# A graph attention layer: transposed nodes kept on chip, and the nodes' half of the update product made earlier

**Trace summary.** How to read it: one execution, slowest core, us unless ns; L and a number is a source line. 1 busy time by engine, 2 the same in 40 slices (tenths; PEclk the granted TensorE clock), 3 DMA queues, 4 the chain that set the end, 5 groups by cost and what they waited for, 6 DMA issues and landing times. The chain is left out here.

```text
span 10111.1 us, 317140 instructions
## 1 busy us (share of the span) xinstructions
PE 7157.4 (71%) x106594; PEld 5762.0 (57%) x106595; DVE 6011.7 (59%) x18492; ACT 3729.0 (37%) x12972; POOL 4714.6 (47%) x6247
## 2 busy tenths in 40 slices
PE   2888866666658849976994997699578798833332
PEld 1555545555547749966993897599434344433332
DVE  6555558888867779987997899699700100011112
ACT  3222216777743326754772675377300000000000
POOL 0777770000016625532551554255267477556665
PEclk9999998888879979988996998799799899855555
DMA  8222225555439949956992997499388899611112
GB/s 328 60 62 62 62 50 171 186 187 187 137 113 310 311 134 260 263 151 162 262 264 55 258 261 194 120 263 263 111 334 335 327 364 366 234 28 18 18 18 18
DMA packets 1841809, 1846.74 MB, mean 183 GB/s; under 512 B 1462965, under 2 KB 1477717, under 8 KB 1796469
## 3 DMA queue, kind: packets, MB, share of 16 engines
q1 hardware_dynamic: 1727618, 1668.62, 53.7%
q0 software_dynamic: 112016, 153.10, 6.0%
q10 hardware_dynamic: 2016, 22.94, 0.6%
HBM read 1481.79 MB, written 360.62 MB: 182 GB/s over the span
## 5 line engine op out<-in xcount | busy, mean ns | idle before, releaser
L1647 POOL TENSOR_TENSOR s_rest<-s_msg 128x196 f32<-128x196 f32 x1488 | 765.1, 514 | 1907.3 <-ACT s_msg L1629 1843.0
L1239 PE MATMUL s_gotd<-m_table_d,s_hot 128*128 x17856 | 1363.4, 205 | 206.2 <-DMA s_hot<-OHT 194.9
L1629 ACT ACTIVATE s_msg<-s_gotd,s_es 128x49 f32<-128x49 f32 x5952 | 1310.4, 304 | 48.4
L1239 PE MATMUL s_gotq<-m_table_s,s_hot 128*128 x17856 | 1280.2, 185 | 6.9 <-issue 6.7
L1239 PEld LDWEIGHTS s_gotd<-m_table_d,s_hot 128*128 128x128 bf16 x17856 | 989.7, 96 | 290.0 <-DMA s_hot<-OHT 196.1
L1909 POOL DMA_INDIRECT REC<-m_sums x800 | 958.8, 1199 | 354.1 <-issue 347.6
L463 POOL DMA_INDIRECT REC<-rec,place x800 | 961.8, 1202 | 260.5 <-issue 227.3
L2188 POOL DMA_INDIRECT l_row<-H,l_rec x816 | 785.4, 963 | 511.7 <-issue 248.1
L1680 DVE TENSOR_REDUCE s_tops<-s_mt 128x512 f32 (+1 forms) x1488 | 1013.5, 681 | 6.7 <-PE s_mt L1590 6.6
L1942 PE MATMUL p_acc<-p_row,p_feats 128*64 128x512 f32 (+1 forms) x4032 | 899.5, 570 | 158.0 <-DMA p_row<-ADJ 155.4
L1239 PEld LDWEIGHTS s_gotq<-m_table_s,s_hot 128*128 128x128 bf16 x17856 | 992.5, 97 | 5.2 <-issue 5.2
(11 more groups left out here) (424 smaller groups left out, 18428.5 us busy)
## 6 DMA issues: line engine op xcount, KB each, us to landing
s_hot<-OHT SPq DMA_DIRECT2D x1488, 384.0 KB
p_row<-ADJ SPq DMA_DIRECT2D x288, 1600.0 KB
s_rec<-REC SPq DMA_DIRECT2D x1488, 98.0 KB
OHT<-a_turned SPq DMA_DIRECT2D x372, 384.0 KB
g_hot<-OHT SPq DMA_DIRECT2D x372, 384.0 KB
ADJ<-a_acc POOLq DMA_DIRECT2D x25, 3200.0 KB
REC<-fill SPq DMA_DIRECT2D x124, 624.0 KB, 10.2
g_rec<-REC SPq DMA_DIRECT2D x372, 108.0 KB
```

The costliest lines, as they stand in the source:

```text
L1239: last = nc.tensor.matmul(out, hot, table[k][:, bass.ds(at, w)], start=(k == 0), stop=(k == 2))
L1629: last = nc.scalar.activation(msg[:, b % KEPT, j], gotd[b % KEPT][:, j, SW:2 * SW], ACT.Copy, scale=es[:, b % 2, j:j + 1])
L1647: nc.gpsimd.tensor_tensor(rest[:, b % KEPT].rearrange("p g w -> p (g w)"), msg[:, b % KEPT].rearrange("p g w -> p (g w)"), upper(msg[:, b ...
```

**Timings so far.**

| | us |
|---|---|
| median of three runs | 10116.11 (10114.59 to 10125.77) |
| the profiled execution's own time | 10112.98 |
| its span in the trace | 10111.1 |
| TensorE (PE) busy in the span | 7157.4 (71%) |
| VectorE (DVE) busy | 6011.7 (59%) |
| ScalarE (ACT) busy | 3729.0 (37%) |
| GpSimd (POOL) busy | 4714.6 (47%) |

**Reference program.**

```python
for i in range(L):                                   # L = 4
    Q = _ln(h @ Wq[i], gq[i], bq[i])
    K = _ln(h @ Wk[i], gk[i], bk[i])
    qi = Q[src]
    kj = K[dst]
    score = (qi * kj).sum(-1) + 0.1 * (edge_attr * qi[:, :RBF]).sum(-1) + logm[dst]
    smax = jax.ops.segment_max(score, src, num_segments=N)
    es = jnp.exp(jnp.minimum(score - smax[src], 20.0))
    denom = jax.ops.segment_sum(es, src, num_segments=N)
    alpha = es / (denom[src] + 1e-10)
    m = h[dst] @ Wm[i]
    aggi = jax.ops.segment_sum(alpha[:, None] * m, src, num_segments=N)
    z = jnp.concatenate([h, aggi], axis=-1) @ Wu[i]  # Wu[i] is 96 x 48
    z = jnp.where(z > 0, z, 0.01 * z)
    h = _ln(h + z, go[i], bo[i])
```

**Patch.**

`hT` is no longer a tile of `attention_tables` and another of `update`, but one tile that is there for all four layers, with a tile `zh` for the nodes' half of the product and a tile `wu` for Wu, which is now loaded in `attention_tables`. The late block of `attention_pass` has 25 products `hT @ Wu[:48]` on TensorE into the PSUM banks that the gathers had used, and ScalarE copies them to `zh`. `update` has no turning of `h`, makes 25 products with Wu in place of 50, and VectorE adds `zh` where it copied.

```diff
@@ attention_tables
-        hT = room.sb("hT", [H, NB * P])
+        hT = mem["hT"]
...
                 sp.dma_start(w[:, H:2 * H], io["L0_gnn_Wk"][layer]).then_inc(s_w, 16)
+                sp.dma_start(mem["wu"][:], io["L0_gnn_Wu"][layer].rearrange("(k p) n -> p k n", p=H)).then_inc(s_w, 16)
                 for k, name in enumerate(("gq", "bq", "gk", "bk")):
                     sp.dma_start(rows[:, k], io["L0_gnn_" + name][layer].partition_broadcast(P)).then_inc(s_w, 16)
...
                 pe.wait_ge(s_copied, QUADS)
-                pe.wait_ge(s_w, 96)
+                pe.wait_ge(s_w, 112)
...
-                dve.wait_ge(s_w, 96)
+                dve.wait_ge(s_w, 112)
@@ attention_pass, the late block
+            @block.tensor
+            def _(pe):
+                for c in range(NB):
+                    last = nc.tensor.matmul(wide[c // SPB][:, (c % SPB) * H:(c % SPB + 1) * H],
+                                            mem["hT"][:, c * P:(c + 1) * P], mem["wu"][:, 0], start=True, stop=True)
+                last.then_inc(s_zh, 1)
+
             @block.scalar
             def _(act):
                 act.wait_ge(s_scale, 1)
                 nc.scalar.activation(scale, scale, ACT.Exp).then_inc(s_exp, 1)
+                act.wait_ge(s_zh, 1)
+                for c in range(3):
+                    n = min(SPB, NB - c * SPB)
+                    nc.scalar.copy(mem["zh"][:, c * SPB:c * SPB + n],
+                                   wide[c][:, 0:n * H].rearrange("p (c w) -> p c w", w=H))
@@ update
-                sp.dma_start(wu[:], io["L0_gnn_Wu"][layer].rearrange("(k p) n -> p k n", p=H)).then_inc(s_w, 16)
...
-                copy_turned(nc, act, hT, H, banks, s_turned, s_copied)
                 copy_turned(nc, act, mT, H, banks, s_turned2, s_copied2)
...
-                turn_nodes(nc, pe, mem["h"], H, banks, s_turned, s_copied, mem["ident"][:])
-                pe.wait_ge(s_copied, QUADS)
                 pe.wait_ge(s_mean, 1)
                 turn_nodes(nc, pe, mean, H, banks, s_turned2, s_copied2, mem["ident"][:])
-                pe.wait_ge(s_w, 32)
+                pe.wait_ge(s_w, 16)
...
-                    nc.tensor.matmul(out, hT[:, c * P:(c + 1) * P], wu[:, 0], start=True, stop=False)
-                    last = nc.tensor.matmul(out, aT[:, c * P:(c + 1) * P], wu[:, 1], start=False, stop=True)
+                    last = nc.tensor.matmul(out, aT[:, c * P:(c + 1) * P], mem["wu"][:, 1], start=True, stop=True)
...
-                    ch.step(v.tensor_copy(z[:, c * SPB:c * SPB + n], zp[:, c, 0:n * H].rearrange(
-                        "p (c w) -> p c w", w=H)))
+                    ch.step(v.tensor_tensor(z[:, c * SPB:c * SPB + n], mem["zh"][:, c * SPB:c * SPB + n],
+                                            zp[:, c, 0:n * H].rearrange("p (c w) -> p c w", w=H), ALU.add))
@@ gnn_stack
+        early(nc, tables, mem, (("hT", [H, NB * P], F32), ("zh", [P, NB, H], F32), ("wu", [H, 2, H], F32)))
         for layer in range(LAYERS):
```

More of the change, by code:

```diff
@@ L1522, in attention_pass @@
             room.sem(n) for n in ("s_rest", "s_split", "s_agg", "s_part", "s_dve", "s_scale", "s_exp"))
+        s_zh = room.sem("s_zh")
         wide = [room.ps(f"gotd{b}", [P, 512]) for b in range(KEPT)]
@@ L1753, in update @@
         wm = room.sb("wm", [H, H])
-        wu = room.sb("wu", [H, 2, H])
-        s_w, s_dve, s_turned, s_copied, s_turned2, s_copied2, s_mean, s_m, s_mc, s_z = (
-            room.sem(n) for n in ("s_w", "s_dve", "s_turned", "s_copied", "s_turned2", "s_copied2", "s_mean", "s_m",
+        s_w, s_dve, s_turned2, s_copied2, s_mean, s_m, s_mc, s_z = (
+            room.sem(n) for n in ("s_w", "s_dve", "s_turned2", "s_copied2", "s_mean", "s_m",
                                   "s_mc", "s_z"))
```

**Effect.** Change in run time: -0.49%.

| | before | after |
|---|---|---|
| median, us | 10116.11 (10111.24 to 10125.77, 5 runs) | 10067.59 (10064.44 to 10069.28, 5 runs) |
| the profiled execution's own time | 10112.98 | 10067.08 |
| its span in the trace | 10111.1 | 10065.2 |
| TensorE busy | 7157.4 | 7153.0 |

The ratio is 0.9951, with a 95% interval of 0.994 to 0.9961: 48.5 us faster. TensorE is busy for nearly as long as before (4.4 us less); part of its work now lies where VectorE is busy too.

A forecast was written before the change was run, and what follows sets the result against it. In `update` TensorE alone was taken to bound the time. Terms 3.4 + 10.7 - 1.2 + 2 - 0.8 = 14.1 us per layer, 56 us in four, gave 10060 us, range 10042 to 10080.

The forecast's parts named there:

- 25 of the 50 small products with Wu: In `update`: 25 products move to a stretch where TensorE idles 68.95 us and are hidden; 10.7 us per layer.
- VectorE's add in place of its copy: In `update`: the add should cost nearly the same as the copy.
- The turning of `h`: In `update`: taking it off TensorE's path gains 3.4 us per layer.
- the turning of the mean then meets the slow clock: In `update`: the mean's turning is now first, so 1.2 us per layer is charged.
- the forecast's two terms: In `update`: 3.4 us gained by not turning `h`, 1.2 us charged for the mean's turning coming first.
- the clock's return: In `update`: full clock lasts about as long, speeding Wm and some Wu products; 2 to 4 us back, 2 counted.
- The load of Wu: In `attention_tables`: queued ahead of four loads, the last of which TensorE awaits; 0.8 us more per layer.
- the way to a slower kernel: In the passes: transfers shift against the gathers, each 650 us pass lengthens 3%, 10130 us; chance of slower 0.02.
- strongest counter-case: In the passes: each 650 us pass lengthens by 3%, giving 10130 us; chance of slower 0.02.
- the rival: In the passes: 3% longer passes of 650 us, priced at 10130 us; chance of slower 0.02.
- the shifted transfers: In the passes: earlier end of `update` or the added load shifts transfers against the gathers; 3% per pass.

The follow-up runs named there:

- `hT` kept alone: Against the kernel before, only `hT` is kept: `update` does not turn `h` but makes all 50 products with Wu; 10117.41 us, ratio 1.0.
- the early product alone: Against the changed kernel, `update` turns `h` once more ahead of the mean, though nothing uses it; 10088.4 us, ratio 0.997.

**Why the prediction was right in its size, and where it was wrong.**

The forecast was 10060 us (10042 to 10080), and 10067.59 was measured, where the kernel before took 10116.11.

**The main cause of the gain** is that 25 of the 50 small products with Wu no longer stand between VectorE and its next step. With these products made early, but `h` still turned a second time in `update`, the critical stretch of `update` (up to VectorE's first read of the products) went from 151.9 to 111.4 us in four layers, 10.1 us each, and the kernel from 10118.56 to 10088.4 us. The products are 0.43 us a pair of matmuls, and they now run in 10.87 us under a late block in which VectorE works for 68.36 us, with them and without them. The forecast had 10.7 us a layer; the products' own stretch fell from 21.5 to 10.9 us on average, 10.5. VectorE's add in place of its copy cost no more, as forecast: the rest of `update` took 67.7 us in four layers before and 67.6 after.

**The turning of `h` was on the path.** The forecast said 3.4 us a layer, less 1.2 because the turning of the mean then meets the slow clock. Measured: TensorE starts on the mean 2.03 us into the stage instead of 5.82 on average, 3.8 us, and turns it in 5.16 us instead of 4.09, a charge of 1.07. With this part alone `update` fell by 12.0 us in four layers, where the forecast's two terms make 8.8. It did not show in that kernel's time of 10117.41 us beside 10118.56: in its trace the four passes were 9.3 us longer than before and the part behind the layers 4.0.

**The step that failed is the clock's return.** The forecast argued that the full clock would last about as long after the new start as before, which makes the products with Wm fast and some of those with Wu as well, and booked 2 us a layer. But the full level lasted 10.2 us in every `update` of the three traces with both `h` and the mean turned ahead of Wm (12 of 12), and 6.8 or 3.4 us in every one of the five with the mean alone (20 of 20), by the granted clock. In all 32 the clock rose 2.8 to 6.0 us after the first transpose and fell 3.2 to 6.3 us after the last one had ended; the transposes take 9.5 to 10.3 us with both turnings and 5.0 to 5.6 with one. With 50 products behind a single turning it lasted 6.8 or 3.4 us, and with 25 behind two it lasted 10.2. So it went with the turning. The forecast had also read the Wm products from the last layer, 7.6 us; in two of the four layers they ran at full clock already, so that 0.9 us a layer was all there was to gain in them. What the later start gave, the shorter full level took: Wm's products went from 6.6 to 6.5 us on average, and those with Wu, which ran at 0.50 before, ran at 0.50 after. The term was 0.1 us a layer, not 2. Before and after, the products with Wu ran at 0.43 us each but for the first few in some layers; that is why halving their number was worth half of their stretch.

**The load of Wu cost less than was forecast, though its stage grew by as much.** The forecast had 0.8 us a layer. The tables took 0.87 more (68.8 to 72.2 us in four), but of this TensorE's longer wait for the last of the loads is only 0.4: it rose from 7.3 us in four layers to 8.9 in this trace, to as much as 9.9 (0.65 a layer) in others, and was 7.7 when Wu's load was put last. The rest is mostly in the products of Q and K, which took 10.6 us on average from their start to VectorE's first read where they took 10.2: the clock is full for some layers' first products and not for others, in kernels with and without the load. That the two numbers agree is in part luck.

**The sum of the stages** is 3.8 + 10.5 - 1.07 + 0.1 - 0.87 = 12.5 us a layer, 50 in four, where 56 was forecast: the difference is mainly the clock's return (-7.5), with the turning's 0.4 a layer against it. The spans of the two traces differ by 45.9, for the passes took 7.6 us more, the part behind the layers 4.1 less, and the part ahead 0.9 more; the medians differ by 48.5. The forecast says that without the clock's return the gain is some 48 us. That this is so near the 48.5 is luck in part: these three, 4.4 us together, were not in it, and the medians lie 2.6 us further apart than the spans.

**A small part of the way to a slower kernel came true.** The forecast gave as its strongest counter-case that each pass of 650 us lengthens by 3%, which would make 10130 us. A pass takes some 716 us from its first gather to the late block and not 650, so 3% of four would be 86 us and end near 10146; the rival was priced too low. The four passes took 7.6 us more, counted from VectorE's first read of Q and K, 764 us each: 0.25%. Of this, about 5 us is in the second pass, and it goes with the program: its steady part (336 of the 372 groups) took 635.5 to 637.2 us in all four traces without a second turning in `update`, and 630.5 to 631.5 in all four with one. One of these had the turning behind the products, where it costs next to nothing, so a shorter critical path in `update` is not what lengthens the pass. It was not the shifted transfers that the forecast named: the second pass was long with `hT` kept alone, which has no added load, and short with the early product alone, which has the load and an `update` that ends 10 us early. That the cause is how the loop lies in the instruction stream is argued and not shown. A turn of the pass's loop (12 groups) took 22.5 to 22.6 us in the four short traces and 22.7 to 22.8 in the four long ones, and within some 20 turns of it instructions were loaded once in the short ones and not at all in the long ones. So the loop does lie otherwise; how this would cost 0.2 us a turn, and in which engine's stream, stays open. The rest of the 7.6 us is no more than comes without an edit: the untouched part behind the layers took from 2808.9 to 2826.4 us over the eight traces, and 2808.9 and 2817.0 in two of the same kernel.

**What to carry to other kernels.**

Read the stage and not the busy share: TensorE, 71% busy over the span, set the pace alone in `update` and was idle for 69 us just ahead of it, and 25 products whose inputs were there early were moved into that idle time for a gain of their full price, 10.5 us a layer. Price moved work by the clock it has now, and do not book a better clock for the rest; here the full clock came with the transposes, and taking half of them away shortened it from 10.2 us to 6.8 or 3.4. When a load is moved, look at which load the consumer waits for in the new place, and queue the new one behind it: that took the wait here from 8.9 us or more back to 7.7 in four layers.

**What the runs showed of the hardware that was not expected.**

- Float32 transposes alone brought TensorE's clock up. After 57 us of idleness, 5.70 us with only the turning of `h` in it had a mean of 0.64, and the next window was at 1.00; in all 12 `update`s that turn `h` first the clock rose before the turning of the mean began. Behind 10.9 us of products with Wu at 0.50, the turning put there brought it back before it ended in all four layers, 3.2 to 5.2 us after the first, for 3.4 us. In no `update` of eight traces did the products with Wu (48 by 128 weights, 48 columns) bring it back to full, though TensorE was busy in 10.90 of 10.94 us. The Trainium skill's page "TensorE: Matmul & The Clock Gate", in "Part 4: PE-mode transpose", says that the full clock does not engage for the transpose mode; these numbers show the opposite for float32 transposes, and the measurement decides.
- Instructions off the critical path seem to change the speed of a loop that comes after them: 336 groups of the second pass took 631.5 us in one trace with 25 transposes and seven copies put behind the products, and 635.5 and 637.1 us in two without. The Trainium skill's page "Runtime: NRT & Kernel Launch", in "Instruction fetch mechanics", says that a taken branch whose target is outside the two pages held must fetch it first. The traces do not show this as the cause: over some 20 turns of the loop (4740 to 5200 us) the DMA queues moved instructions once in the four short traces and never in the four long ones, so that no turn waits for a fetch of its own.
- Two runs of the same changed kernel on two occasions, 10067.59 and 10081.73 us, differ by 14.1 us, nearly as much as the turning of `h` is worth in four layers (15.2), and so do the medians of the kernel before that ran beside them (10116.11 and 10128.13). The ratios, 0.9951 and 0.9949, agree.
